# A conditioned transformer block: bias and conditioning rows as single lines, spread by TensorE

**Profiler page.** How to read it: one execution, slowest core, us unless ns; L and a number is a source line. 1 busy time by engine, 2 the same in 40 slices (tenths; PEclk the granted TensorE clock), 3 DMA queues, 4 the chain that set the end, 5 groups by cost and what they waited for, 6 DMA issues and landing times.

```text
span 227.5 us, 3463 instructions
## 1 busy us (share of the span) xinstructions
PE 215.7 (95%) x1260; PEld 188.1 (83%) x1260; DVE 151.6 (67%) x292; ACT 111.1 (49%) x207; POOL 72.3 (32%) x102
## 2 busy tenths in 40 slices
PE   0898999999999999999999999999999999999994
PEld 0677888897799999999999999888788878889993
DVE  0499875589799998899988973148624852445222
ACT  3157655334633355433368860494449444644440
POOL 1565763001366314752445316046004500200000
PEclk9999999999999999999999999999999999999999
DMA  5994001046866777763566462000610061002002
GB/s 166 339 411 194 3 0 46 0 156 198 274 207 215 250 231 251 232 201 119 173 221 209 133 192 79 3 0 0 225 54 0 6 218 53 3 0 92 0 3 92
DMA packets 18161, 29.86 MB, mean 131 GB/s; under 512 B 2144, under 2 KB 12128, under 8 KB 18016
## 3 DMA queue, kind: packets, MB, share of 16 engines
q1 hardware_dynamic: 15696, 21.25, 29.3%
q10 hardware_dynamic: 2448, 8.39, 9.8%
HBM read 17.58 MB, written 12.06 MB: 130 GB/s over the span
## 4 chain that ended last, share of the span: by engine, by line
PE 78%; DVE 12%; DMA 3%; ACT 2%; issue 2%; SPq 1%; ACTq 1%; DVEq 0%
PE psum L785 34%; PE psum L859 19%; PE psum L914 9%; PE psum L906 5%; PE psum L912 5%; DMA raw<-in_film_wT_dram 3%; PE psum L803 3%; ACT probs L425 2%; PE psum L797 2%; DVE row_max L652 2%; PE psum L777 1%; DVE x_rows L750 1%; SPq L195 1%; DVE raw L672 1%; DVE probsT L677 1%
## 5 line engine op out<-in xcount | busy, mean ns | idle before, releaser
L731 DVE TENSOR_TENSOR G_all<-probs,G_all 128x512 fp32r<-128x512 f32 x32 | 22.6, 717 | 44.4 <-ACT G_all L501 44.4
L859 PEld LDWEIGHTS psum<-V_all,probsT 128*128 128x128 f32 x384 | 47.4, 188 | 2.1 <-DVE probsT L677 0.8
L785 PE MATMUL psum<-hT,w 128*128 128x512 f32 x192 | 49.1, 392 | 0.0
L859 PE MATMUL psum<-V_all,probsT 128*128 128x256 f32 x384 | 48.0, 281 | 0.4 <-DVE probsT L677 0.4
L785 PE MATMUL psum<-hT,G_all 128*128 128x512 f32 x192 | 46.7, 393 | 0.0
L501 ACT ACTIVATE probs<-psum,vcol 128x512 f32<-128x512 f32 x32 | 22.0, 689 | 44.7 <-PE psum L785 44.3
L785 PEld LDWEIGHTS psum<-hT,G_all 128*128 128x128 f32 x192 | 35.0, 188 | 7.3 <-ACT probs L425 0.3
L785 PEld LDWEIGHTS psum<-hT,w 128*128 128x128 f32 x192 | 35.5, 188 | 6.8
L436 ACT CAST probsT<-keys_first 128x1024 fp32r<-128x1024 f32 x16 | 16.8, 1049 | 32.1 <-DVE raw L672 15.5
L341 POOL TENSOR_TENSOR x_rows<-x_rows,add_row 128x256 f32<-128x256 f32 x16 | 11.9, 742 | 63.8 <-DVE probsT L677 63.8
L914 PE MATMUL psum<-w,G_all 128*128 128x512 f32 x84 | 30.5, 398 | 0.0
(11 more groups left out here) (74 smaller groups left out, 256.7 us busy)
## 6 DMA issues: line engine op xcount, KB each, us to landing
keys_first<-crossing SPq DMA_DIRECT2D x64, 128.0 KB, 3.0
crossing<-raw ACTq DMA_DIRECT2D x8, 512.0 KB, 3.7
crossing<-turned ACTq DMA_DIRECT2D x7, 512.0 KB, 3.9
out_dram<-x_rows SPq DMA_DIRECT2D x7, 256.0 KB, 3.1
x_rows<-in_x_dram SPq DMA_DIRECT2D x3, 512.0 KB, 9.0
rows_crossing<-raw SPq DMA_DIRECT2D x3, 512.0 KB, 2.6
raw<-rows_crossing SPq DMA_DIRECT2D x12, 128.0 KB, 2.9
raw<-in_film_wT_dram SPq DMA_DIRECT2D x2, 512.0 KB, 8.6
```

Source lines behind the costliest of these rows:

```text
L731: dve.tensor_tensor(gelu[:, m, LO, :], gelu_full[:, m % 2, :], gelu[:, m, HI, :].bitcast(F32), ALU.subtract).then_inc(gelu_ready, 1)
L785: last = pe.matmul(dst, stationary(a, k), moving(b, k), start=(n == len(tiles) * len(PASSES) - 1), stop=(n == 0))
L859: last = pe.matmul(bank(6 + t % 2, D), probsT[:, t % 2, a, k, :], V_all[:, t // KT * KT + k, s, :], start=(n == 0), stop=(n == KT * len(PA ...
```

**Old kernel.**

| what | value |
|---|---|
| median of 3 runs | 229.21 us (228.74 to 230.01) |
| span of the profiled execution | 227.5 us |
| TensorE matmul busy | 215.7 us, 95% |
| VectorE busy | 151.6 us, 67% |
| ScalarE busy | 111.1 us, 49% |
| GpSimd busy | 72.3 us, 32% |
| chain that ended last: TensorE, VectorE, transfers | 78%, 12%, 3% |

**Task.**

```python
def film(x, cond, w, b):
    ss = cond @ w + b
    scale, shift = jnp.split(ss, 2, axis=-1)
    return x * (1.0 + scale[:, None, :]) + shift[:, None, :]
h = film(rmsnorm(x, norm1_w), cond, film1_w, film1_b)
Q, K, V = h @ q_w + q_b, h @ k_w + k_b, h @ v_w + v_b
scores = einsum('bnd,bmd->bnm', Q, K) * D ** (-0.5)
x = x + (softmax(scores) @ V @ proj_w + proj_b)
h = film(rmsnorm(x, norm2_w), cond, film2_w, film2_b)
return x + gelu(h @ mlp_w1 + mlp_b1) @ mlp_w2 + mlp_b2
```

**Modification.** The two conditioning rows and the two query and key bias rows come as one line of 1024 numbers on one partition, and the two output bias rows as a line of 512; ScalarE issues these loads and that of the vectors. TensorE multiplies each line with a row of ones and so spreads it over the partitions; ScalarE copies the conditioning rows out of PSUM. The load of the key weights for the bias terms is gone: TensorE makes the three query-bias terms from the transposed key weights and the spread query bias. The film weights of the first norm come in two loads, scale and shift. In group 0 ScalarE makes the first half of the columns and VectorE the second, and ScalarE the high part of the second half, straight from PSUM; the first G product takes its passes in another order. The bias row of the output is made after the first G product.

```diff
-            load(vcol[:, :], vectors, vec_in)
-            load(cond_rows[0], rows[0:B, :].partition_broadcast(P), wide_in)
-            load(film_wT[0], film1_wT, film_in[0])
+            load(film_wT[0][:, 0:DT, :], film1_wT[:, 0:DT, :], film_scale_in)
+            load(film_wT[0][:, DT:, :], film1_wT[:, DT:, :], film_in[0])
             load(raw[:, QK_END:VP_END], vp_weights, wvp_in)
             load_x(1)
-            load(wk, k_w, k_in)
-            load(bias_rows[:, :, :], rows[B:B + 2, :].partition_broadcast(P), k_in)
-            load(add_row[:, :, :], out_bias.partition_broadcast(P), rows_in)
...
+            act.dma_start(rows_line, rows.rearrange("r n -> (r n)").rearrange("(a n) -> a n", a=1)
+                          ).then_inc(rows_line_in, 16)
+            act.dma_start(vcol[:, :], vectors).then_inc(vec_in, 16)
+            act.dma_start(bias_line, out_bias.rearrange("r n -> (r n)").rearrange("(a n) -> a n", a=1)
+                          ).then_inc(bias_line_in, 16)
+            act.wait_ge(cond_spread, 1)
+            act.copy(cond_rows[0].rearrange("p r n -> p (r n)"), bank(2)).then_inc(cond_ready, 1)
+            act.wait_ge(bq_spread, 1)
+            act.copy(bq_wide.rearrange("p t n -> p (t n)"), bank(3, D)).then_inc(bq_ready, 1)
             squares(0, GT // 2)
...
-            columns(0, 0, slice(0, 1))
+            act.wait_ge(xT_done, 1)
+            act.activation(h_full[:, 0, :], bank(0), ACT.Identity, bias=coef[:, 0, 0:1, DT],
+                           scale=coef[:, 0, 0:1, 0]).then_inc(h_done, 1)
+            act.wait_ge(second_full, 1)
+            act.activation(hT[:, HI, 1, 0:GW], bank(1), ACT.Identity, bias=coef[:, 0, 0:1, DT + 1],
+                           scale=coef[:, 0, 0:1, 1]).then_inc(second_high, 1)
...
-            dve.wait_ge(wide_in, 16)
+            dve.wait_ge(cond_ready, 1)
+            dve.wait_ge(film_scale_in, 16)
+            film_products(0, 0, g_place(LO), range(DT))
             dve.wait_ge(film_in[0], 16)
-            film_products(0, 0, g_place(LO))
+            film_products(0, 0, g_place(LO), range(DT, 2 * DT))
             coefficients(0, 0)
+            dve.wait_ge(xT_done, 1)
+            dve.wait_ge(coef_ready, 1)
+            dve.tensor_scalar(h_full[:, 1, :], bank(1), coef[:, 0, 0, 1:2], coef[:, 0, 0, DT + 1:DT + 2],
+                              ALU.mult, ALU.add).then_inc(second_full, 1)
+            dve.wait_ge(bias_summed, 1)
+            dve.tensor_scalar(small[:, 0:DT + 1], bank(3)[:, 384:384 + 2 * (DT + 1)].rearrange(
+                "p (n r) -> p n r", r=2)[:, :, 0], SCALE, None, ALU.mult).then_inc(bias_scaled, 1)
...
-            squares(1)
             low_columns(0, slice(0, GW))
-            dve.wait_ge(k_in, 32)
-            bq, bk = bias_rows[:, 0, :], bias_rows[:, 1, :]
-            for n, (a, b) in enumerate([(wk[:, j, :], bq) for j in range(DT)] + [(bk, bq)]):
-                dve.tensor_tensor_reduce(g_place(HI)(n), a, b, 1.0, 0.0,
-                                         ALU.mult, ALU.add, small[:, n:n + 1]).then_inc(bias_ready, 1)
+            squares(1)
...
             dve.wait_ge(addrow_done, 1)
-            dve.wait_ge(rows_in, 16)
-            dve.tensor_tensor(add_row[:, 0, :], bank(7, D), add_row[:, 0, :], ALU.add).then_inc(addrow_ready, 1)
+            dve.tensor_copy(add_row[:, :, :].rearrange("p r n -> p (r n)"), bank(7)).then_inc(addrow_ready, 1)
...
+            pe.wait_ge(line_ready, 1)
+            pe.wait_ge(rows_line_in, 16)
+            pe.matmul(bank(2), ones_line, rows_line[:, 0:B * D], start=True, stop=True).then_inc(cond_spread, 1)
+            for e in range(DT):
+                last = pe.matmul(bank(3)[:, e * P:(e + 1) * P], rows_line[:, B * D + e * P:B * D + (e + 1) * P], ones_line,
+                                 start=True, stop=True)
+            last.then_inc(bq_spread, 1)
             for e in range(DT):
                 pe.wait_ge(wqk_in[e], 16)
...
             transpose_rows(0)
+            pe.wait_ge(bq_ready, 1)
+            for d in range(DT):
+                for e in range(DT):
+                    pe.matmul(bank(3)[:, 384 + 2 * d:386 + 2 * d], wkT[:, e, d * P:(d + 1) * P], bq_wide[:, e, 0:2],
+                              start=(e == 0), stop=(e == DT - 1))
+            for e in range(DT):
+                last = pe.matmul(bank(3)[:, 384 + 2 * DT:386 + 2 * DT], bq_wide[:, e, :], wkT[:, e, D:KW],
+                                 start=(e == 0), stop=(e == DT - 1))
+            last.then_inc(bias_summed, 1)
             pe.wait_ge(wvp_in, 16)
...
+            def bias_row():
+                pe.wait_ge(wide_ready, DT)
+                pe.wait_ge(bias_line_in, 16)
+                pe.matmul(bank(7), ones_line, bias_line, start=True, stop=False)
+                for e in range(DT):
+                    last = pe.matmul(bank(7, D), bv_wide[:, e, :], wp[:, e, :], start=False, stop=(e == DT - 1))
+                last.then_inc(addrow_done, 1)
...
             for g in range(GROUPS):
                 project_g(g)
+                pe.wait_ge(h_done, column_parts(g, DT - 1))
+                if g == 0:
+                    pe.wait_ge(second_full, 1)
+                    bias_row()
```

More of the change, by code:

```diff
@@ L129, in film_block_kernel @@
         bv_wide = flat_probs[:, 0:DT * P].rearrange("p (t n) -> p t n", t=DT)
-        wk = flat_probs[:, 256:256 + DT * D].rearrange("p (t n) -> p t n", t=DT)
-        bias_rows = flat_probs[:, 768:768 + 2 * D].rearrange("p (r n) -> p r n", n=D)
+        bq_wide = flat_probs[:, 256:512].rearrange("p (t n) -> p t n", t=DT)
+        ones_line = flat_probs[0:1, 512:512 + P]
+        rows_line = flat_probs[0:1, 640:640 + (B + 2) * D]
+        bias_line = turned_even[0:1, 0:2 * D]
         gelu_full = flat_probs[:, 0:1024].rearrange("p (a n) -> p a n", a=2)
@@ L143, in bank @@
             return psum[:, i, 0:w]
-        vec_in, wvp_in, rows_in, w1_in = map(sem, ("vec_in", "wvp_in", "rows_in", "w1_in"))
+        vec_in, wvp_in, w1_in = map(sem, ("vec_in", "wvp_in", "w1_in"))
         w2_in = [sem(f"w2_in{n}") for n in range(4)]
@@ L149, in film_block_kernel @@
         film_in = [sem("film1_in"), sem("film2_in")]
+        film_scale_in, rows_line_in, bias_line_in = sem("film_scale_in"), sem("rows_line_in"), sem("bias_line_in")
         x_in = [sem(f"x_in{g}") for g in range(GROUPS)]
@@ L159, in film_block_kernel @@
         zeroed, ident_ready, ones_ready = sem("zeroed"), sem("ident_ready"), sem("ones_ready")
-        k_in, wide_in, film_sums = sem("k_in"), sem("wide_in"), sem("film_sums")
+        line_ready, wide_in, film_sums = sem("line_ready"), sem("wide_in"), sem("film_sums")
+        cond_spread, cond_ready = sem("cond_spread"), sem("cond_ready")
+        bq_spread, bq_ready, bias_summed = sem("bq_spread"), sem("bq_ready"), sem("bias_summed")
         shift_ready, coef_ready = sem("shift_ready"), sem("coef_ready")
@@ L163, in film_block_kernel @@
         vp_done, vp_hi, vp_ready = sem("vp_done"), sem("vp_hi"), sem("vp_ready")
-        bias_ready = sem("bias_ready")
         wide_ready, addrow_done, addrow_ready = sem("wide_ready"), sem("addrow_done"), sem("addrow_ready")
@@ L171, in film_block_kernel @@
         xT_done, h_done, h_hi, h_ready = sem("xT_done"), sem("h_done"), sem("h_hi"), sem("h_ready")
+        second_full, second_high = sem("second_full"), sem("second_high")
         G_done, G_hi, G_ready = sem("G_done"), sem("G_hi"), sem("G_ready")
@@ L184, in film_block_kernel, with column_parts @@
             sem, ("hidden_done", "gelu_done", "gelu_ready", "mlp_done"))
+        def column_parts(n, d):
+            return max(1, n * DT + d)
         x_v = x.rearrange("b (p t) n -> p b t n", t=KT)
@@ L245, in cross_rows @@
                 sp.wait_ge(rows_out, 16 * g)
-                sp.wait_ge(h_done, DT * (GROUPS + g))
+                sp.wait_ge(h_done, column_parts(GROUPS + g - 1, DT - 1))
                 for q in range(QT):
@@ L270, in _ @@
             pool.memset(ident[:, :], 0.0).then_inc(zeroed, 1)
+            pool.memset(ones_line, 1.0).then_inc(line_ready, 1)
             pool.memset(power[:, :], -0.5).then_inc(ones_ready, 1)
@@ L288, in high_columns @@
             def high_columns(n, g):
-                for d in range(DT):
-                    pool.wait_ge(h_done, n * DT + d + 1)
+                for d in range(DT if n > 0 else 1):
+                    pool.wait_ge(h_done, column_parts(n, d))
                     pool.tensor_scalar(hT[:, HI, d, g * GW:(g + 1) * GW], h_full[:, d, :], 1.0, 0.0, ALU.mult, ALU.add
@@ L571, in low_columns @@
                 for d in parts:
-                    dve.wait_ge(h_hi, n * DT + (d + 1))
+                    if n == 0 and d == 1:
+                        dve.wait_ge(second_high, 1)
+                        dve.wait_ge(second_full, 1)
+                    else:
+                        dve.wait_ge(h_hi, column_parts(n, d))
                     dve.tensor_tensor(hT[:, LO, d, tokens], h_full[:, d, :], hT[:, HI, d, tokens].bitcast(F32),
```

(42 more changed lines are left out.)

**Estimate beforehand.** It took TensorE's program order in the opening 23 us as the bound: plus 2.5 to 3.4 us of added work, against 1.3 us counted for quicker QK, net about plus 1.5 us, 230.7 us, range 228.6 to 232.3 us.

**Effect.** Slower: a run takes 1.3% more time than it did.

The changed kernel took 232.13 us (median of 4 runs, 231.91 to 232.76). The ratio to the kernel before is 1.0128 with a 95% interval of 1.0105 to 1.0152, so it is slower by about 2.9 us. One run of the kernel before took 433.38 us and is left out of the ratio. The profiled execution's span went from 227.5 to 230.3 us.

A forecast was written before the change was run, and what follows sets the result against it.

The forecast's parts named there:

- Where it acts: Opening 23 us, before the first rows are through: time added to TensorE's queue before 22.63 us likely moves the end one for one.
- The loads: Opening: four wide loads removed, so film weights come in earlier and coefficients earlier than at about 12.2 us.
- The added work: TensorE, between the first transposes and the second group: small products and bias line together add 2.5 to 3.4 us.
- the small products: TensorE, query bias: six products in two passes each, twelve weight loads at 0.2 us, estimated 1.5 to 2.4 us.
- the bias line: TensorE: 512 columns in two passes at 0.25 us per 256 columns, about 1.0 us added.
- VectorE's wait: VectorE waits for the bias row behind the first G product before freeing the banks of G; no size given.
- the credit for a quicker QK product: QK product: early spreads may bring TensorE to the quick pace, up to 3.1 us to be had; 1.3 us counted.
- later squares of the first group: ScalarE's squares wait behind two copies of spread rows, so normalised rows and transposes come later; no separate size.
- The shared columns: Group 0's columns made in parallel save 0.7 us, counted in the strongest way to the other side.
- the favourable case: Opening: short early spreads, quick QK, cheap small products and parallel columns give 227.9 us; chance of faster 0.24.

**Why the prediction was right in direction and too small in size.**

**The main cause.** The slowdown of 1.28% arises in the opening, where the second group's G product starts 3.03 us later (25.66 against 22.63 us), and it stands on two parallel paths that the change lengthened to nearly the same length. On one, TensorE runs six query-bias products (1.24 us) and then the output bias row (2.12 us) in program order, ahead of the second group's transposes, which start at 20.26 us instead of 18.30 us. Before, the bias row took 1.03 us and stood ahead of the first G product, where VectorE did not wait for it; now VectorE waits 2.04 us for it before it can go on to empty the banks of G. On the other path, VectorE makes its half of the first columns (0.81 us), waits 0.42 us for the query-bias products and makes the low columns (1.20 us) before the second group's squares, so GpSimd's inverse norm for that group starts at 16.73 us and not at 14.61 us, and its rows are ready at 19.69 us. With only the output bias row made the old way the kernel took 232.59 us (a ratio of 1.0116 to the kernel before), with only the second group's squares moved ahead of the query-bias terms and the low columns in VectorE's order 232.46 us (1.0136), both no better than the changed kernel (1.0128); with the two together 230.37 us (1.0060). The query-bias products lie on both paths, and with them alone put back the way they were the kernel took 230.55 us (1.0047). With all bias parts and the load of the vectors put back and the squares moved ahead it took 228.85 us (0.9993).

**Where it acts: right as a place, not as a rule.** The prediction said that the opening decides, that TensorE works through it with little idle time, and that time added to its queue moves the end one for one. The place is right: the new chain of waits shows TensorE without a gap from 7.18 to 20.44 us. But before the change the chain ran on VectorE from 10.30 us up to the second G product, which the prediction had read too, and TensorE had 1.56 us of waits between the start of QK and that product. One for one did not hold the other way either: the old output bias row takes the bias line, 1.05 us, off TensorE, and alone it gave nothing.

**The loads: right, without effect.** The film weights did come in earlier, and the first coefficients were ready at 11.30 us instead of 12.17 us. VectorE then waited 1.19 us for TensorE's first transposes before it could use them.

**The added work: a little high.** It put 2.5 to 3.4 us on TensorE: 1.5 to 2.4 us for the small products and 1.0 us for the bias line. They measured 1.24 and 1.05 us, 2.3 us together. The small products cost 0.10 us for each of the twelve weight loads, where the prediction took up to 0.2 us from the loads of the value product.

**VectorE's wait: named, not priced.** The prediction said that VectorE now waits for the bias row ahead of the banks of G, but gave it no term. VectorE stood idle for 2.04 us there, and TensorE later 1.24 us for VectorE. Of the latter, 0.68 us is the two small instructions for the second sequence's film coefficients, which took 1.02 us against 0.34 us before. They run beside GpSimd's high columns (22.28 to 23.59 us) here; the same holds, at the same length, in the kernel with only the vectors put back and in the one with only the squares moved, and where the two do not meet they took at most 0.39 us. Why was not tested.

**The step that failed: the credit for a quicker QK product.** Against the added work the prediction set a gain of up to 3.1 us from QK matmuls at the quick pace, which later squares of the first group would eat into; it counted 1.3 us of it and came to plus 1.5 us, 230.7 us. The credit was zero: the QK product took 3.81 us before and after. Nor did the later squares hold anything up: ScalarE's began at 5.46 us instead of 4.64 us, but the first transposes follow the QK product in the chain without a gap. The size of the credit was wrong as well. It compared a matmul's duration in the rows (638 ns) with the pace of another product (1.99 us for eight, 249 ns each); but durations of pipelined matmuls overlap, and the QK product's own pace is 3.81 us for eight, 476 ns each, so at most 3.81 - 1.99 = 1.8 us were to be had. The Trainium skill, "Perfetto Trace Analysis", section "Tensor Engine Instruction (MATMUL, LD_WEIGHTS)", says that the end of a matmul in the profile is estimated from the instruction, not observed; this trace agrees, as eight times 638 ns would be 5.1 us. Without the credit the added work stands alone, plus 2.5 to 3.4 us, which holds the measured 2.9. That is partly chance, as the two added terms measured 2.3 us: from the start of QK to the second G product TensorE was busy for 17.24 us against 14.73 us before, 2.51 us more, and waited 0.32 us less; the other 0.84 us of the 3.03 us is the later start of QK, which the prediction did not have.

**Why the pace stayed slow.** TensorE was busy from 2.26 to 5.15 us with the spreads, then idle for 2.03 us until the weights landed, and the QK product ran at the slow pace again. The granted clock reads 1.00, the 2.4 GHz level, through this whole stretch, though the pace goes from 476 ns in the QK product to 246 ns in the value product (1.97 us for eight). The Trainium skill, "TensorE: Matmul & The Clock Gate", section "What's actually happening", says that the throttled clock is the default and activity releases it. The slow first and quick later products agree with that, but the granted clock's column does not show it, so the clock as the reason is not shown here. Whether work that fills the gap of 2.03 us would have made QK quicker was not tried.

**What it left out.** It did not see that moving the second group's squares behind the low columns makes a path of its own. Taking the bias row's share off TensorE alone therefore gave nothing. It also did not foresee that the weights land later (QK at 7.18 and not 6.34 us). With the load of the vectors put back behind the weights the QK product started at 6.78 us and the kernel took 231.52 us, a ratio of 1.0080 (1.0050 to 1.0111) against 1.0128 (1.0105 to 1.0152); that share is not settled, nor what delays the remaining 0.4 us. The shared columns, put at 0.7 us in the favourable case, are still in the kernel that came back to 0.9993, and no gain of theirs is to be seen.

**What to carry to other kernels.**

Taking work off the engine that the chain runs on does not help where it goes to one that is nearly as full: here VectorE's three reductions left the chain, and TensorE, which had 1.56 us of waits in that stretch, got 2.51 us more to do. Look at what idle time the receiving engine has, and at who waits for the moved work in order. When undoing a suspect gives nothing, read the new chain before acquitting it: here two paths of nearly equal length hid each other: the bias row and the squares gave 0.7% back as a pair and nothing singly. Take the cost of a run of matmuls from its total over its count, not from the duration of one.

**What the runs showed of the hardware.**

A product with two moving columns is not nearly free: twelve such instructions took 1.24 us, 0.10 us each, while their weight loads show 192 ns each and overlap. A product with one row of weights costs by its columns all the same: the spread of the bias line, two instructions of 512 columns, took 1.05 us in the chain, and the four instructions of 256 columns with 128 rows of weights behind it 1.07 us. In the timelines the same spread shows 1.12 us, and the first spread of as many columns, on an engine that had been idle, 2.04 us. The first transposes, the same eight instructions in every kernel, took 0.87 to 1.72 us in the chains; single milestones of the opening are not to be compared to better than that difference of 0.85 us.

Two small VectorE instructions took 1.02 us in the chain of a kernel where they ran beside GpSimd's high columns, and 0.34 us in that of the kernel before, where they did not.
